# A macaron block with windowed attention on eight cores: a new order of the same operations on every engine

**Profile.** How to read it: one execution, slowest core, us unless ns; L and a number is a source line. 1 busy time by engine, 2 the same in 40 slices (tenths; PEclk the granted TensorE clock), 3 DMA queues, 4 the chain that set the end, 5 groups by cost and what they waited for, 6 DMA issues and landing times.

```text
span 175.0 us, 4483 instructions; the slowest of 8 cores (167.7 to 175.0 us)
## 1 busy us (share of the span) xinstructions
PE 148.0 (85%) x1626; PEld 118.8 (68%) x1626; DVE 116.5 (67%) x266; ACT 99.0 (57%) x244; POOL 101.8 (58%) x116
## 2 busy tenths in 40 slices
PE   7797899998994799996899998900999769999982
PEld 7695797795884378783677686800688548878761
DVE  6567653486615926879695996906779198997833
ACT  2363687997892648594687928700479304352440
POOL 5289269697993189665999938991144003631100
PEclk9999999999999579999699999995699978999999
DMA  5899525310995499479799299997048952440101
GB/s 83 252 246 270 185 103 201 68 19 8 237 108 123 135 168 104 148 147 212 198 180 216 46 253 253 90 93 180 4 151 149 178 165 32 76 141 25 39 30 60
DMA packets 61741, 23.51 MB, mean 134 GB/s; under 512 B 52344, under 2 KB 58072, under 8 KB 61592
## 3 DMA queue, kind: packets, MB, share of 16 engines
q1 hardware_dynamic: 27800, 21.07, 48.9%
q10 hardware_dynamic: 33920, 2.16, 18.4%
HBM read 13.49 MB, written 9.73 MB: 133 GB/s over the span
## 4 chain that ended last, share of the span: by engine, by line
DMA 38%; PE 28%; SPq 11%; DVE 11%; ACT 5%; issue 5%; ACTq 0%; DVEq 0%
DMA scores<-ssb 17%; DMA lg<-scores 16%; SPq L384 7%; DMA X_sb<-x 5%; PE psS L912 4%; PE psV L973 3%; PE psK L849 3%; PE psK L865 3%; ACT ssb L761 3%; PE psQ L871 3%; PE psK L854 2%; PE psQ L987 2%; PE psF L938 2%; DVE psS L470 2%; DVE lg L478 2%
## 5 line engine op out<-in xcount | busy, mean ns | idle before, releaser
L580 POOL TENSOR_TENSOR prod<-kT,qT 128x512 f32<-128x512 f32 (+1 forms) x24 | 36.1, 1531 | 3.7 <-PE psF L938 3.1
L555 POOL TENSOR_TENSOR f_rstd<-f_mv,mhalf 128x1 f32<-128x1 f32 x16 | 10.2, 638 | 32.1 <-DVE f_mv L417 32.1
L593 POOL TENSOR_TENSOR fpv<-Vm,ex 128x512 f32<-128x512 f32 x16 | 16.6, 1060 | 10.6 <-DMA Vm<-values 6.2
L470 DVE SCALAR_TENSOR_TENSOR psS<-psS,lg 128x640 f32<-128x640 f32 x8 | 6.7, 832 | 19.6 <-DMA lg<-scores 19.6
L849 PE MATMUL psK<-xk,wk 128*128 128x128 f32 x128 | 17.8, 282 | 1.0 <-DVE xr L439 0.5
L849 PEld LDWEIGHTS psK<-xk,wk 128*128 128x128 f32 x128 | 15.6, 191 | 3.6 <-issue 2.2
L865 PE MATMUL psK<-wv,ka 128*128 128x256 f32 x64 | 17.1, 390 | 0.6 <-ACT ka L661 0.6
L938 PE MATMUL psF<-prod,small_sb 128*32 128x256 f32 x128 | 10.3, 447 | 8.6 <-DVE gate L509 8.6
L648 ACT ACTIVATE f_xT<-psX 128x256 f32<-128x256 f32 x16 | 6.2, 389 | 19.4 <-PE psX L825 19.4
L871 PE MATMUL psQ<-a_xT,w 128*128 128x128 f32 x128 | 16.9, 288 | 0.0
L871 PEld LDWEIGHTS psQ<-a_xT,w 128*128 128x128 f32 x128 | 16.1, 203 | 1.0 <-issue 1.0
(11 more groups left out here) (87 smaller groups left out, 355.4 us busy)
## 6 DMA issues: line engine op xcount, KB each, us to landing
scores<-ssb SPq DMA_DIRECT2D x8, 512.0 KB, 4.5
pk<-probabilities SPq DMA_DIRECT2D x24, 128.0 KB, 3.8
lg<-scores SPq DMA_DIRECT2D x32, 66.0 KB, 4.0
probabilities<-ex ACTq DMA_DIRECT2D x8, 264.0 KB, 7.8
Vm<-values SPq DMA_DIRECT2D x8, 256.0 KB, 4.2
w<-w_qkvg SPq DMA_DIRECT2D x1, 1024.0 KB, 11.4
probabilities<-pk SPq DMA_DIRECT2D x2, 512.0 KB
values<-V SPq DMA_DIRECT2D x8, 128.0 KB, 3.9
```

The lines of the kernel that those rows point to most:

```text
L555: nc.gpsimd.tensor_tensor(rstd, mv[:, 1:2], mhalf[:, :], ALU.pow).then_inc(S[who + "_rstd"], 1)
L580: last = nc.gpsimd.tensor_tensor(prod[:, :, k:k + n, :], keys, qT[:, t % 2, :, :].unsqueeze(2) .to_broadcast([P, DC, n, P]), ALU.mult)
L593: last = nc.gpsimd.tensor_tensor(fpv[:, k:k + n, :].rearrange("p o (h d) -> p o h d", d=HD), src.rearrange("p o (h d) -> p o h d", d=HD), ...
```

**Old kernel.**

| what | value |
|---|---|
| times of the kernel | 177.34 and 184.8 us, median 181.07 |
| the profiled execution's own time | 176.79 us |
| its span on the slowest core | 175.0 us (cores 167.7 to 175.0) |
| PE busy | 148.0 us, 85% |
| DVE, POOL, ACT busy | 116.5, 101.8, 99.0 us |
| DMA in the chain that ended last | 38%, PE 28%, SyncE's queue 11%, DVE 11% |
| DMA bytes | 23.51 MB, mean 134 GB/s |

**Computes.**

```python
x = x + 0.5 * ffn(layernorm(x))
x = x + attn(layernorm(x))
x = x + 0.5 * ffn(layernorm(x))

def ffn(x):                      # x_prev: the token before
    xr = mu_r * x + (1 - mu_r) * x_prev
    xk = mu_k * x + (1 - mu_k) * x_prev
    return sigmoid(xr @ W_r.T) * (square(relu(xk @ W_k.T)) @ W_v.T)

def attn(x):                     # 16 heads of 16 dims, 40 offsets
    q, k, v = split_heads(x @ qkv_w.T + qkv_b)
    for i, o in enumerate(OFFSETS):      # 0..32, 48, 64, 96, 128, 192, 256, 384
        logit[i] = (q . shift(k, o)) * inv * (1 + q . scale_embed[i]) + pos_bias[i]
    p = softmax(logit over the offsets)
    out = sum_i p[i] * shift(v, o_i) * if_gain
    return (out * sigmoid(x @ gate_w.T + gate_b)) @ out_w.T + out_b
```

**Patch.** Only the numbers in `PLACES` differ, and with them the order in which each engine issues its parts. Operations, shapes, tiles, buffers and transfers are the same. The new numbers come from a schedule worked out with every transfer inside the tiles taken 1.8 times as long as in a trace; the numbers of one column are the tiles 0 to 7. The table has 74 lines of which all but a few numbers change; these are the parts that matter most.

```diff
@@ -66,74 +66,74 @@
 PLACES = {
...
-    "f0_end": (16.94, 21.15, 24.78, 35.05, 44.31, 58.28, 67.18, 81.51),
...
-    "scores": (29.38, 43.97, 58.41, 62.33, 79.42, 83.42, 95.69, 113.85),
...
-    "qs": (32.98, 53.59, 67.53, 73.73, 88.19, 98.91, 104.24, 123.89),
...
-    "near": (35.40, 49.81, 64.68, 70.82, 85.26, 91.40, 102.04, 119.78),
...
-    "mult": (40.19, 54.62, 69.47, 75.64, 90.05, 100.21, 107.47, 125.71),
...
-    "vload": (46.94, 56.54, 72.64, 75.83, 93.22, 94.14, 111.88, 121.60),
...
-    "pload": (54.27, 73.56, 82.39, 95.06, 109.61, 116.91, 126.74, 138.43),
-    "fpv": (54.41, 65.95, 76.91, 87.89, 99.54, 109.25, 117.98, 134.20),
...
-    "pv": (65.11, 80.68, 92.15, 108.16, 119.67, 128.18, 132.45, 143.71),
...
-    "f1_stats": (82.74, 88.83, 111.82, 119.61, 132.33, 140.37, 144.50, 149.52),
...
-    "f1_store": (122.52, 140.70, 141.17, 148.68, 153.23, 154.56, 160.74, 162.37),
...
+    "f0_end": (16.18, 22.37, 25.09, 35.84, 44.16, 56.73, 65.04, 91.10),
...
+    "scores": (28.02, 37.81, 50.72, 64.75, 90.02, 95.66, 117.83, 129.65),
...
+    "vload": (32.46, 42.12, 83.36, 84.22, 125.74, 145.44, 150.40, 165.88),
+    "near": (35.97, 50.50, 62.77, 76.24, 100.54, 108.28, 129.16, 143.74),
...
+    "qs": (44.22, 54.59, 67.62, 77.68, 98.73, 122.94, 135.86, 147.94),
+    "mult": (47.08, 59.32, 72.82, 85.96, 113.68, 124.43, 141.76, 155.98),
...
+    "fpv": (52.82, 68.05, 94.82, 105.78, 135.96, 159.22, 169.30, 175.23),
...
+    "pload": (68.06, 81.24, 93.00, 111.32, 136.30, 146.30, 166.74, 174.46),
+    "pv": (80.56, 91.06, 105.22, 123.90, 148.66, 165.10, 177.04, 182.31),
...
+    "f1_stats": (92.02, 103.98, 118.58, 134.16, 154.38, 172.02, 183.14, 187.30),
...
+    "f1_store": (176.58, 177.02, 177.46, 179.64, 186.53, 190.91, 197.07, 198.70),
 }
```

More of the change, by code:

```diff
@@ L68 @@
 PLACES = {
[7 rows of a table removed]
-    "zero": (11.46,),
[3 rows of a table removed]
[L80 to L84, removed]
[4 rows of a table removed]
-    "kbd": (26.96, 40.31, 51.74, 56.49, 67.70, 77.44, 93.27, 108.69),
-    "vg": (27.49, 38.24, 47.89, 56.53, 75.45, 85.99, 96.71, 111.97),
@@ L91 @@
-    "prod": (28.70, 38.77, 49.59, 61.13, 70.80, 80.93, 93.65, 104.43),
-    "scores": (29.38, 43.97, 58.41, 62.33, 79.42, 83.42, 95.69, 113.85),
[L93 to L96, removed]
-    "qs": (32.98, 53.59, 67.53, 73.73, 88.19, 98.91, 104.24, 123.89),
@@ L98 @@
[L98 to L102, removed]
-    "near": (35.40, 49.81, 64.68, 70.82, 85.26, 91.40, 102.04, 119.78),
-    "fsb": (36.01, 48.52, 62.61, 70.68, 81.80, 92.86, 103.18, 114.84),
-    "farT": (37.92, 49.77, 63.35, 71.21, 83.10, 94.57, 103.71, 115.85),
-    "flg": (38.72, 50.92, 64.30, 72.68, 84.19, 96.93, 106.93, 116.92),
@@ L107 @@
-    "mult": (40.19, 54.62, 69.47, 75.64, 90.05, 100.21, 107.47, 125.71),
[L108 to L111, removed]
-    "vload": (46.94, 56.54, 72.64, 75.83, 93.22, 94.14, 111.88, 121.60),
-    "sum": (48.22, 60.27, 80.23, 87.55, 98.47, 106.19, 118.33, 134.98),
@@ L121 @@
-    "ftok": (62.34, 73.13, 84.57, 96.40, 104.12, 115.79, 123.64, 141.52),
-    "pv": (65.11, 80.68, 92.15, 108.16, 119.67, 128.18, 132.45, 143.71),
-    "at": (68.12, 84.10, 95.93, 111.35, 126.61, 131.86, 141.05, 147.15),
-    "out": (78.35, 84.69, 106.86, 116.17, 127.20, 134.87, 142.25, 147.74),
-    "x_att": (79.76, 87.08, 109.60, 117.86, 129.30, 137.49, 143.59, 149.01),
[11 rows of a table removed]
[7 rows of a table added]
+    "zero": (10.01,),
[3 rows of a table added]
+    "a_stats": (17.14, 26.01, 30.33, 36.80, 50.60, 61.07, 78.31, 92.70),
+    "a_nrm": (19.24, 26.81, 31.13, 37.85, 51.40, 61.98, 79.11, 93.82),
@@ new lines @@
+    "a_norm": (20.36, 28.32, 34.01, 41.56, 54.84, 65.41, 84.88, 96.32),
+    "a_T": (21.08, 29.06, 35.55, 43.98, 56.20, 71.30, 98.49, 100.34),
+    "mask": (21.24, 22.80, 27.81),
+    "a_xT": (21.61, 30.42, 39.08, 45.91, 61.32, 71.83, 99.02, 100.87),
[4 rows of a table added]
+    "kbd": (25.58, 35.29, 46.30, 57.73, 86.61, 92.44, 113.27, 125.83),
+    "V": (26.88, 34.95, 54.09, 61.75, 88.60, 101.10, 118.12, 142.62),
+    "scores": (28.02, 37.81, 50.72, 64.75, 90.02, 95.66, 117.83, 129.65),
+    "vstore": (28.16, 35.53, 55.03, 62.33, 113.44, 123.38, 138.42, 148.42),
@@ new lines @@
+    "ssb": (29.35, 40.49, 53.40, 66.43, 91.37, 96.99, 121.75, 134.67),
+    "ob": (29.37, 30.14, 39.85, 61.21, 76.44, 77.21, 103.21, 103.98),
+    "sstore": (30.54, 41.68, 54.59, 67.62, 92.56, 98.18, 122.94, 135.86),
+    "gate": (30.81, 48.62, 56.28, 73.60, 89.18, 101.68, 118.70, 143.20),
+    "wo": (30.82,),
+    "prod": (32.13, 41.00, 56.49, 71.72, 80.11, 98.49, 112.34, 139.63),
+    "vload": (32.46, 42.12, 83.36, 84.22, 125.74, 145.44, 150.40, 165.88),
+    "near": (35.97, 50.50, 62.77, 76.24, 100.54, 108.28, 129.16, 143.74),
@@ new lines @@
+    "far": (39.59, 48.51, 68.34, 76.56, 93.48, 104.10, 126.74, 144.47),
+    "fsb": (42.16, 50.94, 69.75, 77.97, 94.89, 105.51, 130.78, 147.17),
+    "farT": (42.74, 51.76, 70.28, 78.50, 95.42, 107.64, 133.36, 147.70),
+    "flg": (43.49, 54.47, 70.81, 82.54, 95.95, 111.17, 133.98, 152.64),
+    "qs": (44.22, 54.59, 67.62, 77.68, 98.73, 122.94, 135.86, 147.94),
+    "mult": (47.08, 59.32, 72.82, 85.96, 113.68, 124.43, 141.76, 155.98),
+    "bias": (47.98, 60.22, 73.72, 86.86, 114.58, 125.33, 143.08, 156.88),
@@ new lines @@
+    "mx": (48.87, 62.21, 74.61, 87.75, 115.47, 127.13, 143.97, 157.77),
+    "sub": (49.76, 63.10, 75.50, 89.06, 116.79, 128.02, 144.86, 159.06),
+    "exp": (51.35, 64.06, 78.38, 90.02, 119.38, 128.98, 145.82, 163.01),
+    "sum": (52.82, 67.93, 83.74, 108.40, 123.16, 131.04, 151.84, 164.98),
+    "fpv": (52.82, 68.05, 94.82, 105.78, 135.96, 159.22, 169.30, 175.23),
+    "rcp": (56.44, 69.24, 90.34, 109.71, 128.86, 145.70, 153.58, 168.28),
+    "pstore": (56.96, 71.18, 81.00, 101.26, 124.09, 134.35, 148.06, 164.40),
@@ new lines @@
+    "rsx": (57.28, 86.16, 95.30, 112.82, 130.33, 153.01, 156.90, 169.50),
+    "vp": (60.05, 79.73, 83.61, 102.96, 122.82, 140.53, 151.37, 167.81),
+    "rsT": (63.62, 86.73, 103.01, 118.87, 134.47, 153.58, 159.18, 175.88),
+    "g2": (64.15, 89.90, 103.54, 126.18, 141.32, 158.62, 172.70, 182.19),
+    "ftok": (65.96, 76.34, 98.61, 119.26, 145.99, 163.01, 173.14, 180.22),
+    "pload": (68.06, 81.24, 93.00, 111.32, 136.30, 146.30, 166.74, 174.46),
+    "pv": (80.56, 91.06, 105.22, 123.90, 148.66, 165.10, 177.04, 182.31),
@@ L137 @@
+    "at": (83.27, 93.77, 107.93, 126.66, 151.37, 167.81, 179.75, 185.02),
+    "out": (87.86, 99.45, 112.34, 132.47, 151.96, 168.65, 181.42, 185.61),
+    "x_att": (90.63, 100.63, 116.32, 133.65, 153.87, 171.51, 182.63, 186.79),
[11 rows of a table added]
 }
```

**After the run.** The edit cost 8.2% of the run time.

The new order takes 191.9 us (median of 11 runs), the kernel before 179.79 us (median of 10). The ratio is 1.0822, with a 95% interval of 1.0746 to 1.0899: slower by 8.2%. Several executions of each kernel were disturbed on one die and read some per cent longer; the ratios, and every time from here on that is not called a median of all, leave them out. So taken, the new kernel needs 191.5 us and the kernel before 191.5 / 1.0822 = 177 us.

A forecast was written before the change was run, and what follows sets the result against it. The prediction took TensorE to bound most of the kernel. From 176.8 us it took 5 us of recovered idle time and added 9 us of late work and waits, giving 181 us, 80% range 171 to 192 us.

The forecast's parts named there:

- 9 us of new waits and work: Price at the end and in the middle: about 6 us of output and feed-forward plus some 3 us of waits.
- TensorE bounds most of the kernel: Between 85 and 110 us TensorE is busy 24.0 of 25 us; a new order can recover only idle time.
- About 5 us come back of the 8.6 us: Far scores wait 8.6 us for the scaled gate behind a late softmax; about 5 us was expected to be recovered.
- 3 us of waits in the middle: Mid-kernel waits for parts held back, some 3 us lost.
- One tile more of output and feed-forward: Work left behind the store of scores 7, in the kernel's end, costing about 6 us.
- SyncE reads the near scores of tile 7 ahead of the moved values of tiles 5 to 7: In SyncE's queue: three tiles' far products, outputs and second feed-forward parts run after that read; before, only tile 7's values followed.
- Most transfers take 2.9 to 3.9 us: Real transfers were stretched 1.8 times in the plan only, so parts were put late that will be ready early.
- The strongest way to the other side: Loaded transfers really are long, the hole closes whole, TensorE fills the tail: 170 us; chance 0.22 of over 2% faster.

**Why the prediction had the direction right and the size and the reason wrong.**

The prediction added up 176.8 us, less 5 us of TensorE's idle time, plus 9 us of new waits and work, to 181 us. The kernel took 191.9 us.

The main cause: in the second third of its work, the new order runs second feed-forward parts of the first tiles ahead of the far products and far values of the last ones. On core 4 GpSimd then stands idle for 13.1 us, and in the last 7.0 of them the far products of tile 7 could have run. As the traces read, the long chain of softmax, far products and outputs of tiles 4 to 7 is left for an end with too little to fill its waits: from the store of the near scores of tile 7 to the end the new kernel takes 58.7 to 60.0 us, by core, and the kernel before 45.8 to 47.1 us. The number for where the order does it: with the new order up to its place 111 and the old order behind it the kernel took 180.1 us (ratio to the kernel before 1.0247), with the new order up to place 128 it took 189.9 us (1.0779), and the whole new order has 1.0822. So most of the loss comes with the order between those two places. It does not show in the same stretch in both: with the change-over at place 128 the part behind that store took 46.0 us as before, but the store came 9.5 us later, behind a wait of 9.56 us for the read-back of the values of tile 4.

- **TensorE bounds most of the kernel, and a new order can only recover its idle time.** This held: the work is the same, and it was idle time that changed. TensorE's busy time on core 4 went from 148.0 to 150.8 us, the span from 175.0 to 186.3 us; 8.5 of the 11.3 us are idle time. It grew instead of shrinking.
- **About 5 us come back of the 8.6 us in which TensorE's far scores wait for VectorE's scaled gate.** This step failed. That wait was read on the slowest core; by core it was 4.2 to 9.2 us. In the new kernel it is gone, but two waits of 4.85 and 4.54 us (core 4, and nearly the same on every core) stand behind the store of the near scores of tile 7: for GpSimd's far products of tile 7, and for VectorE's scaled gate. With 5 us recovered and 3 us of waits in the middle, that store should have come 2 us sooner. On core 4 it did (127.4 instead of 129.0 us), by luck of the core that was read: on the mean of the eight cores it came 2.8 us later (128.2 instead of 125.4 us).
- **One tile more of output and feed-forward is left for the end, about 6 us.** This is the term that missed most. From that store to the end the new kernel takes 12.9 us more on core 4 (58.9 instead of 46.0 us) and 12.8 us more on the mean. TensorE's work in it grew by only 1.3 us (38.7 to 40.0 us), so it is not a tile's output and feed-forward that was added. What grew is GpSimd's work, from 11.4 to 22.3 us, since the far products of tile 7 and the values of tiles 4 and 5 came behind the store. They take 4.3 + 3.6 + 3.6 = 11.5 us by their durations in the trace.
- **SyncE reads the near scores of tile 7 ahead of the moved values of tiles 5 to 7, so that their outputs run late.** This was named as the mechanism, and undoing it alone gives nothing back. With the read-backs of the values put ahead the kernel took 192.5 us, but that move also delayed the near scores of tile 6 by 7.5 us on core 4. With the products of the values put ahead as well it took 195.2 us, and there the near scores of tile 6 were read only 3.0 us later and the store of tile 7's near scores was issued 0.9 us sooner. In the old order the late read-backs of tiles 5 and 6 cost 4% (183.9 against 176.4 us), so they can cost time; in the new order other waits stood right behind them.
- **Most transfers take 2.9 to 3.9 us, so parts were put late that will be ready early.** The durations were read too short: on core 4 of the kernel before, the median from issue to landing is 4.5 us for the stores of the near scores and 4.0 us for their read-backs, with 8.4 us as the longest. Parts did come late. The softmax of tile 4 started on core 4 at 104.8 us instead of 95.1 us, but with the new order up to just before it, where it started at 101.9 us, the loss was only 2.5%. The sum left GpSimd out: 13.1 us idle up to 126.8 us, in front of the normalizer of tile 3 of the second feed-forward part, which needs that tile's attention output. The far products of tile 7 stood behind it. Their queries and keys were made by ScalarE by 117.4 us, and their buffer was let go by the far scores of tile 6 at about 119.8 us, 11.4 us before they started. These are ScalarE's and TensorE's lines on core 4 of the new kernel:

```profile
116.30 0.62 ACT L687 ACTIVATE qT<-psQ,small_sb 128x128 f32<-128x128 f32 x2
116.82 0.62 ACT L695 ACTIVATE kT<-psQ,small_sb 128x128 f32<-128x128 f32 x2
...
118.73 1.06 PE L938 MATMUL psF<-prod,small_sb 128*32 128x256 f32 x16
```

With those products put ahead of that normalizer they did start at 120.7 us, instead of 131.2 us. The kernel then took 191.4 us, no less than the new order itself, so taking away this one wait gives nothing back. The Trainium skill, TensorE: Matmul & The Clock Gate, section "Architectural detail: the array is 16× 32×32, not 1× 128×128", says that ScalarE and VectorE take their queues strictly in order, and GpSimd does so on each of its cores. The trace agrees: the far products have all they need from about 119.8 us, and nothing of GpSimd runs until the normalizer ahead of them starts at 126.8 us.

The strongest way to the other side was that long transfers are the real ones and that the new order hides them. It does hide them: the share of DMA in the chain fell from 38% to 13%, and to 3 or 4% on seven of the eight cores. The time did not follow, because a slack for transfers is bought by putting other work between the links of the chain, and the waits that this made were longer than those it hid.

**What is shown and what is argued.** Shown: the order behind the store of tile 4's scores makes most of the loss. The new order up to there and the old one behind took 177.0 us (one run) against 174.8 to 177.1 us; the other way about took 187.9 us (one run). Shown too: the old order behind the store of tile 7 does not repair it (191.8 us), nor does moving the values alone or the softmax of tile 7 alone (191.4 us).

That GpSimd's late work is the link that counts is argued from the traces, and the runs do not bear it out as a plain count. Four kernels had 10.8 to 11.7 us of it behind the store on core 4 (the kernel before, and the new order up to the store of tile 4's scores, to 111 and to 128 with the old one behind), and needed 46.0 to 47.0 us from there to the end. Three had 22.3 to 23.2 us (the new order, the new order up to tile 7's store, and the old order up to tile 4's store with the new one behind), and needed 58.9 to 61.0 us. But with the far products of tile 7 put ahead 18.0 us of it were left, and the end still took 57.3 us; and the kernel before with the read-backs of the values of tiles 5 and 6 late had only 15.9 us and took 57.3 us as well, from a store that came 8.6 us sooner:

```profile
128.08:185.40 57.32, 40.62 (x436) 30.92 (x434) 36.06 (x81) 17.97 (x45) 18.05 (x21) 0.91 0.50 108
...
120.39:177.70 57.31, 39.30 (x434) 31.95 (x432) 33.68 (x83) 18.95 (x51) 15.94 (x21) 0.88 0.39 91
```

This points to when the values and the products come, and in front of what they stand, rather than to how much of GpSimd's work is left. A kernel in which the products, the values, the softmaxes and the scales' transposes are all moved up together, and nothing else, was not tried. So it stays open how the loss is shared among them.

**What to carry to other kernels.**

An order of fixed queues that is worked out for slow transfers buys its slack with other tiles' work, and the chain of the last tile pays for it. Look on each engine, and not on the busiest alone, for what is left behind the last tile's entry into its long chain, and for idle time in front of a part while the next one is ready. Read it on all cores: the slowest core of one run can show a gain where the mean shows a loss. If one move does not help, compare whole prefixes of the two orders: a hybrid that changes over on all engines at one cut finds the costly stretch in a few runs. Read its trace as well, since the change-over can bring a wait that neither order has.

**What the runs showed that had not been expected.**

TensorE's granted clock fell behind the long wait. Short stretches of the new kernel, core 4; the columns are the time, the busy time of TensorE's matmuls and weight loads, VectorE, ScalarE and GpSimd, then TensorE's clock, the DMA share and GB/s:

```profile
131.00:136.00 5.00, 0.51 (x8) 0.28 (x12) 4.80 (x11) 2.54 (x9) 4.44 (x4) 0.67 0.78 179
136.00:141.00 5.00, 5.00 (x34) 2.95 (x26) 2.96 (x6) 1.54 (x2) 0.00 (x0) 0.64 0.98 203
141.00:146.00 5.00, 3.64 (x71) 2.62 (x70) 2.25 (x5) 1.94 (x5) 0.00 (x0) 1.00 1.00 161
```

TensorE stood for 4.85 us before 135.5 us. It then worked through the next 5 us at a granted clock of 0.64, part of it at 1.2 instead of 2.4 GHz, and had the full clock again from 141 us. The kernel before shows the same behind its 8.6 us wait, which ended at 122.3 us:

```profile
122.00:127.00 5.00, 4.74 (x38) 3.24 (x46) 4.08 (x12) 1.80 (x3) 0.81 (x2) 0.68 0.04 14
```

The whole end behind the store of tile 7's near scores ran at 0.88 against 0.96 in the kernel before. This is a small part of the loss: TensorE's busy time there grew by 1.3 us.

Moving the values ahead, read-backs and products, made the kernel slower than the new order itself (195.2 against 191.5 us), with waits of 5.25 and 6.00 us where there had been 4.85 and 4.54 us.
